# Layer 0 between two scans: normalisation ahead of z, depthwise and delta work moved up in the engines' orders

## The chip, the cores and the metric

One core of a Trainium2 chip runs the whole network. The engines have instruction streams of their own and meet only through semaphores: TensorE (PE in the rows), VectorE (DVE), ScalarE (ACT), GpSimd (POOL), and SyncE (SP), which issues the DMAs. The metric is the device time of one execution in microseconds, as the median of several runs.

## The reference, cut to what matters

The network has four layers; the change touches layer 0 alone. Its input is four images of 64 x 64 positions with 128 channels. For each image the right half of the channels goes through this (the left half goes through two 3x3 convolutions and joins at the end):

```python
right = silu(bn(conv1x1(right, cv1_w)))
xh, z = split(einsum('bhwd,ed->bhwe', right, in_proj_w))
xh    = silu(depthwise_conv3x3(xh, dw_w) + dw_b)
xs    = [xh by rows, xh by columns, and both reversed]        # four directions
delta = softplus(einsum(x_proj then dt_w) + dt_b);  B, C = x_proj rows
h_t   = exp(delta_t * A) * h_(t-1) + delta_t * u_t * B_t      # scan over 4096 positions
y     = sum over the 16 states of h * C, plus D * xs, summed over the directions
y     = (y - mean) / sqrt(var + 1e-5) * ln_g + ln_b           # over the channels
xr    = silu(bn(conv1x1(einsum(y * silu(z), out_proj_w), cv_w)))
out   = silu(bn(conv1x1(concat(left, xr), cv3_w))) + x
```

The products of `out_proj_w` with `cv_w` and of `x_proj` with `dt_w` are formed once at the start.

## The kernel before, in words

`layer0` lays channels on the 128 partitions and positions along the free axis. A loop over the four images has three stages. The chunks spoken of are 512 positions (eight image rows), eight to an image; the scans work on 1024 positions.

**Front.** TensorE runs `right(g)` (cv1) and `left(g)` (cv2) for four groups of 1024 positions and `in_xh(g)`; ScalarE takes them (`take_right`, L644; `take_left`, L650; `take_xh`, a copy into the padded image PH, L657). The depthwise convolution of chunk j is two taps on TensorE (`depthwise(j)`, L469, into PSUM) and seven on VectorE (L1013), of which the first reads PSUM and the other six read PH and XH, both in SBUF. ScalarE applies SiLU (`take_dw(j)`, L682 and L683, into XC and XH). GpSimd normalises the left half (`norm0`, L942). Once chunks 0 and 1 are through, TensorE forms delta's argument (`halves(WDT...)`, L367 with WDT), ScalarE works out the parts of softplus (L695 to L719), GpSimd adds them and forms delta and delta times u (L911, L916, L922, L927), and delta is split in three bfloat16 parts, `high_part`, `middle`, `low_part` (ScalarE L731, L735, L739; the last two after a matmul). SyncE brings each part into the stack S, sends delta times u to DRAM (`store_du`), and loads it broadcast over the states (`load_dub`, L280); GpSimd multiplies each load by B (`times_b`, L931). SyncE stores XH in four parts (`store_xh`, L285); VectorE's first scan waits for all four, as the scans overwrite XH.

**Scans.** Sixteen steps with sixteen scans each (VectorE L1041), with products by C, and sums over states on TensorE (L426). They begin when the stores of XH have landed, when the first exponentials are there (L747) and the first product with B.

**Tail.** When the last sum is out (`take_y`, L765), TensorE forms z in eight matmuls through two banks (L591) and ScalarE takes them with SiLU (L868). Beside it VectorE adds YB to YA, four chunks (L1056). Then, for g = 0 and 1 with four chunks each: centring (L597), squares (L873), mean of the squares (L601), Ln and Exp (L877, L880), the product with ln_g and 1/sqrt (L1064), and the one with z (L1068). The additions of group 1 stand behind group 0's products in VectorE's order. `xr(g)` (L607, taken at L886) and `out(g)` (L614, taken at L893) and the sum with the input (L1076) follow, and the results are stored. ScalarE loads a table before z (SiLU), before the squares (Ln and Exp) and before `take_xr` (SiLU).

All orders are written out by hand; each engine runs its own in order. A matmul of 32-bit operands shows as two passes in the rows. The waits that the text speaks of:

```python
pe.wait_ge(dw_up, b * NCH + 2)                 # two chunks of XH through SiLU
halves(WDT[:, 0:P], XH[:, 0:CL]).then_inc(arg_mm, 1)
depthwise(3)
```

Of the kernel before, what the change touches and what calls it, by code (L numbers as in the profile page):

```python
# [5 lines left out]
ALU = mybir.AluOpType  # L6
# [86 lines left out]
def layer0(nc, xT, pack, sel, x1):  # L93

    with ExitStack() as ctx:
# [134 lines left out]

        def rows_for(j):
            return min(j // 2 * 2 + (2 if j % 2 == 0 else 4), NCH)
# [19 lines left out]
        def _(sp):  # L252
# [8 lines left out]
            def image(b, more):  # L261
# [25 lines left out]
                sp.wait_ge(dw_up, b * NCH + 4)  # L287
                store_xh(0)
                store_xh(1)
# [10 lines left out]
                sp.wait_ge(dw_up, (b + 1) * NCH)  # L300
                store_xh(2)
# [49 lines left out]
        def _(pe):  # L351
# [10 lines left out]
            with pe.Fori(0, NB) as b:  # L362
# [97 lines left out]
                def depthwise(j):  # L460
# [3 lines left out]
                    if j < 2:  # L464
                        pe.wait_ge(r_up, b * NGR + j + 5)
                    else:
                        pe.wait_ge(dw_acc, (b * NCH + j - 2) * DWV + 1)
                    for t in range(DWV, 9):
                        ins = nc.tensor.matmul(PS[:, j % 2, :], w("dw_pe", (t - DWV) * P, P), tap(j, t),  # L469
                                               start=(t == DWV), stop=(t == 8))  # L470
# [39 lines left out]
                for g in (0, 1, 2):  # L510
                    right(g)
                in_xh(0)
                right(3)
                in_xh(1)
                depthwise(0)
                left(0)
                left(1)
                in_xh(2)
                depthwise(1)
                left(2)  # L520
                left(3)
                in_xh(3)
                depthwise(2)
# [7 lines left out]
                depthwise(5)  # L531
                pe.wait_ge(bb_up, s0 + 1)
                rows_c(0, XH[:, 0:CL])
                depthwise(6)
                c1(1)
                depthwise(7)
                pe.wait_ge(cb_up, s0 + 1)
                middle(s0)
                low_part(s0)

# [47 lines left out]
                for g in range(NGR):  # L588
                    for odd in range(2):
                        pe.wait_ge(z_up, (b * NGR + g) * 2 + odd + 1)  # L590
                        nc.tensor.matmul(PS[:, odd, :], w("in_z", odd * P, P), AB[:, 1 - odd, g * CH:(g + 1) * CH],  # L591
                                         start=True, stop=True).then_inc(z_mm, 1)
                pe.wait_ge(z_up, (b + 1) * NCH + 2)
                for g in range(2):
                    for i in range(4):
                        pe.wait_ge(ln_dve, b * 16 + g * 8 + i + 1)
                        nc.tensor.matmul(PS[:, i, :], w("center"), YA[:, (4 * g + i) * CH:(4 * g + i + 1) * CH],  # L597
                                         start=True, stop=True).then_inc(ln_pe, 1)
                    for i in range(4):
                        pe.wait_ge(ln_act, b * 24 + g * 12 + i + 1)  # L600
                        nc.tensor.matmul(PS[:, 4 + i, :], w("ones"), H[:, i * CH:(i + 1) * CH],  # L601
                                         start=True, stop=True).then_inc(ln_pe, 1)
                def xr(g):
                    pe.wait_ge(ln_dve, (b + 1) * 16)
# [20 lines left out]
        def _(act):  # L625
# [12 lines left out]
            with act.Fori(0, NB) as b:  # L638
# [130 lines left out]
                take_right(1)  # L769
                take_right(2)  # L770
                take_xh(0)
                take_right(3)
                take_xh(1)
                take_left(0)
                take_left(1)
                take_xh(2)
                take_left(2)
                take_left(3)
                take_xh(3)
# [16 lines left out]
                take_c(0, s0)  # L796
                begin_ya(0)
                take_c1(0, 2)
                take_dw(4)
                begin_ya(1)  # L800
                high_part(s0)
                begin_ya(2)
                take_dw(5)
                middle(s0)
                begin_ya(3)
                take_c1(1, 3)
                take_dw(6)
                low_part(s0)
                begin_ya(4)
                begin_ya(5)  # L810
                begin_ya(6)
                take_dw(7)
                nc.scalar.preload_act_table_set(EXP_LN)
                begin_ya(7)
                exp_a(0, 0, b * UNITS)
                exp_a(0, 1, b * UNITS + 1)

# [1762 lines left out]
```

## Time and profile before

| what | us |
|---|---|
| median of 3 runs | 7036.9 (7023.29 to 7044.16) |
| profiled execution | 7022.78 |
| its span, first to last instruction | 7021.0 |
| layer 0 | the first 4210 of them |
| VectorE busy over the span | 5256.4 (75%) |
| TensorE | 5096.6 (73%) |
| GpSimd | 4055.2 (58%) |
| ScalarE | 3585.2 (51%) |

The busy shares are means over stages with different limits, so they don't tell what a change in one stage is worth. For that one reads the timeline of the stage: which instruction starts after an idle time, what ended that time (the releaser in brackets), and whether the engine is full from there on. Where equal rows follow each other without a gap they are merged, with their count and their time from the first start to the last end. TensorE's clock has two levels, 1.2 and 2.4 GHz; the granted clock of a stretch is given as a share of the higher.

### The profile page before, as it was taken

What the parts mean: (1) busy time and instruction counts of PE and PEld (TensorE: products, weight loads), DVE (VectorE), ACT (ScalarE), POOL (GpSimd) and SP (SyncE); (2) the same over time, 40 slices, a digit from 0 to 9 for tenths busy, and PEclk for the clock granted to TensorE, in tenths of its full rate; (3) what the DMA queues carried; (4) which work ended last, traced back from release to release, by engine and by line L of the source; (5) the groups of instructions that cost most, each with busy time, mean ns of one, the idle gap of its engine ahead of it and who ended that gap; (6) DMA issues with size and microseconds to landing.
All of it is one profiled execution on the core that took longest, in us unless ns stands there. A gap on an engine that the chain in (4) does not pass through costs nothing. (4 is left out here: it accounts for less than half of the span.)

```text
span 7021.0 us, 68695 instructions
## 1 busy us (share of the span) xinstructions
PE 5096.6 (73%) x17990; PEld 2144.5 (31%) x17990; DVE 5256.4 (75%) x4668; ACT 3585.2 (51%) x6117; POOL 4055.2 (58%) x2153
## 2 busy tenths in 40 slices
PE   6666656666666666666666657787789899899789
PEld 2221112221112221112221113344444433444468
DVE  7999987999988999978999975555556522799421
ACT  5666656666656666656665654435521165322430
POOL 5889955989855988856988942010045500567200
PEclk8887878888878888878988778888889999999875
DMA  5777755777755777745777741000000000000024
GB/s 156 183 177 178 179 137 147 178 175 183 182 134 144 179 179 182 183 132 141 184 180 182 183 119 45 0 6 1 0 7 0 10 0 0 1 0 0 15 79 148
DMA packets 222662, 756.69 MB, mean 108 GB/s; under 512 B 32896, under 2 KB 33024, under 8 KB 219264
## 3 DMA queue, kind: packets, MB, share of 16 engines
q1 hardware_dynamic: 222336, 753.09, 41.8%
q8 instruction: 113, 1.85, 0.1%
q14 instruction: 213, 1.74, 0.1%
HBM read 633.42 MB, written 67.11 MB: 100 GB/s over the span
## 5 line engine op out<-in xcount | busy, mean ns | idle before, releaser
L931 POOL TENSOR_TENSOR l_R<-l_R 128x1024 f32<-128x1024 f32 x1024 | 2392.5, 2357 | 333.5 <-DMA l_R<-l_du 296.6
L1041 DVE TENSOR_TENSOR_SCAN l_PS<-l_PS,l_HL,l_R 128x1024 f32<-128x1024 f32 x896 | 2107.4, 2352 | 189.4 <-ACT l_PS L747 116.7
L396 PE MATMUL l_PS<-l_S,l_SEL 96*128 96x512 bf16 x2048 | 754.0, 457 | 1381.0 <-ACT l_HL L760 1247.7
L747 ACT ACTIVATE l_PS<-l_PS,l_A 128x512 f32<-128x512 f32 x2048 | 1268.5, 658 | 871.8 <-PE l_PS L396 871.7
L1047 DVE TENSOR_TENSOR l_R<-l_PS,l_R 128x1024 f32<-128x1024 f32 x896 | 1097.4, 1225 | 31.0
L396 PEld LDWEIGHTS l_PS<-l_S,l_SEL 96*128 96x128 bf16 x2048 | 137.1, 103 | 2169.1 <-ACT l_HL L760 1912.7
L426 PE MATMUL l_PS<-l_R,l_W 128*32 128x512 f32 x4096 | 611.8, 724 | 19.7 <-DVE l_R L1047 19.6
L367 PE MATMUL l_PS<-l_R,l_W 128*128 128x512 f32 x1024 | 587.9, 704 | 12.4 <-ACT l_MID L735 9.6
L1734 POOL TENSOR_TENSOR l2f_H<-l2f_PR 128x512 f32<-128x512 f32 x128 | 161.8, 1264 | 713.4 <-DVE l2f_PR L1817 707.8
L2047 POOL TENSOR_TENSOR l3a_H<-l3a_SQ 128x512 f32<-128x512 f32 x128 | 274.7, 2146 | 458.6 <-DVE l3a_SQ L2147 458.6
L760 ACT COPY l_HL<-l_PS 128x1 f32<-128x1 f32 x896 | 144.3, 161 | 462.3 <-DVE l_R L1047 460.0
L935 POOL TENSOR_TENSOR l_R<-l_R 128x1024 f32<-128x1024 f32 x128 | 301.0, 2352 | 95.6 <-ACT l_HL L760 95.3
L2023 ACT ACTIVATE l3a_RST<-l3a_PS 128x512 f32<-128x512 f32 x256 | 152.9, 597 | 390.9 <-PE l3a_PS L1957 380.9
L1274 POOL TENSOR_TENSOR l_AB<-l_T,l_SG 128x256 f32<-128x256 f32 x128 | 93.3, 729 | 372.8 <-ACT l_SG L1251 364.9
L367 PEld LDWEIGHTS l_PS<-l_R,l_W 128*128 128x128 f32 x1024 | 234.1, 229 | 233.3 <-issue 191.5
L1041 DVE TENSOR_TENSOR_SCAN l_R<-l_PS,l_HL,l_R 128x1024 f32<-128x1024 f32 x128 | 299.8, 2342 | 0.0
L1964 PE MATMUL l3a_PS<-l3a_SC,l3a_W 128*128 128x512 f32 x512 | 244.7, 600 | 17.0 <-DVE l3a_SC L2141 14.9
L1690 PE MATMUL l2f_PS<-l2f_W,l2f_XN 128*128 128x512 f32 x512 | 252.0, 618 | 0.0
L1957 PE MATMUL l3a_PS<-l3a_W,l3a_XS 128*128 128x512 f32 x512 | 248.4, 609 | 0.7 <-DVE l3a_RT L2081 0.7
L1817 DVE TENSOR_TENSOR l2f_PR<-l2f_PS,l2f_GATE 128x1024 f32<-128x1024 f32 x128 | 156.7, 1224 | 121.6 <-PE l2f_PS L1690 120.0
L1937 PE MATMUL l3a_PS<-l3a_XN,l3a_W 128*128 x512 | 239.8, 609 | 4.0 <-DVE l3a_XN L1122 4.0
L426 PEld LDWEIGHTS l_PS<-l_R,l_W 128*32 128x32 f32 x4096 | 121.3, 124 | 365.4 <-issue 363.9
(347 smaller groups left out, 8930.4 us busy)
## 6 DMA issues: line engine op xcount, KB each, us to landing
l_R<-l_du SPq DMA_DIRECT2D x1024, 512.0 KB, 6.4
l_du<-l_R SPq DMA_DIRECT2D x64, 512.0 KB, 2.9
l_R<-l_u SPq DMA_DIRECT2D x56, 512.0 KB, 9.7
l_R<-xT SPq DMA_DIRECT2D x8, 2048.0 KB, 7.9
l_u<-l_R SPq DMA_DIRECT2D x32, 512.0 KB, 4.3
l_S<-l_HI SPq DMA_DIRECT2D x256, 64.0 KB, 2.3
l_S<-l_MID SPq DMA_DIRECT2D x256, 64.0 KB, 5.5
l_S<-l_LO SPq DMA_DIRECT2D x256, 64.0 KB, 6.0
```

What stands on the lines that cost most here:

```text
L367: ins = nc.tensor.matmul(PS[:, out + h, :], weights, tile[:, h * CH:(h + 1) * CH], start=start, stop=stop)
L396: nc.tensor.matmul(PS[:, 2 * (n % 2) + h, :], SEL[0:96, r * P:(r + 1) * P], S[:, k % 2, q, h * CH:(h + 1) * CH], start=True, stop=True).th ...
L426: ins = nc.tensor.matmul(PS[32 * q:32 * q + 32, Y_BANK + h, :], w("sum8", 32 * r, 32), HC[n % HCRING][:, h * CH:(h + 1) * CH], start=m == ...
L747: ins = nc.scalar.activation(bank, bank, ACT.Exp, scale=A[:, k * NG + g:k * NG + g + 1])
L931: nc.gpsimd.tensor_tensor(DBU[n % BRING], DUB[n % DRING], BB[k % 2], ALU.mult).then_inc(dbu_up, 1)
L935: nc.gpsimd.tensor_tensor(HC[n % HCRING], HC[n % HCRING], CB[k % 2], ALU.mult).then_inc(hp_up, 1)
L1041: nc.vector.tensor_tensor_scan(to[:, ::turn], h[:, ::turn], DBU[n % BRING][:, ::turn], HL[:, k * NG + g:k * NG + g + 1], ALU.mult, ALU.add ...
L1047: nc.vector.tensor_tensor(HC[n % HCRING], h, CB[k % 2], ALU.mult).then_inc(hc_up, 1)
L1690: ins = nc.tensor.matmul(PS[:, (t % 2) * 2 + half, :], tile(t), w("experts", half * CH, CH), start=True, stop=True)
L1957: nc.tensor.matmul(PS[:, half, :], XS[:, t // 4 % 2, (t % 4) * P:(t % 4 + 1) * P], w("v", half * CH, CH), start=True, stop=True).then_inc( ...
L1964: ins = nc.tensor.matmul(PS[:, W_BANK[t % 2] + half, :], w("downto" if t % 2 else "upto"), V[:, t % 2, 4 * half:4 * half + 4, :].rearrange ...
L2047: nc.gpsimd.tensor_tensor(H1[:, :, :], Y[:, 0:4, :], Y[:, 4:8, :], ALU.add).then_inc(h1_up, 1)
```

## The change

It has two parts.

**Between scans and output.** The normalisation comes first and z behind it. VectorE does all eight additions in a row, then the eight products with ln_g (straight into YA, one for each chunk, from banks 0 to 7), then the eight products with z. TensorE's order is centring of group 0, means of group 0, centring of group 1 (into banks 4 to 7), means of group 1 (into banks 0 to 3), then z, through four banks instead of two. `xr(g)` waits for all of z and for the chunks of its own group, not for all of YA. ScalarE loads one table, ahead of z's SiLU.

**In the front.** Depthwise groups stand earlier in TensorE's order (chunk 0 right behind `in_xh(0)`, into banks 6 and 7 for chunks 0 and 1), `take_xh` earlier in ScalarE's; `high_part`, `middle` and `low_part` and the matmuls for them stand one or more chunks earlier; `begin_ya` and `c1(1)` stand later. SyncE stores part 0 of XH after two chunks, and part 1 with parts 2 and 3 after all eight.

```diff
...
+def dw_bank(j):
+    return F_BANK + j if j < 2 else j % 2
 def rows_for(j):
...
         def store_xh(c):
...
-        sp.wait_ge(dw_up, b * NCH + 4)
+        sp.wait_ge(dw_up, b * NCH + 2)
         store_xh(0)
-        store_xh(1)
         sp.wait_ge(hi_up, s0 + 1)
...
         sp.wait_ge(lo_up, s0 + 2)
...
         sp.wait_ge(dw_up, (b + 1) * NCH)
+        store_xh(1)
         store_xh(2)
         store_xh(3)
...
-            if j < 2:
-                pe.wait_ge(r_up, b * NGR + j + 5)
-            else:
+            if 2 <= j < 4:
+                pe.wait_ge(r_up, (b + 1) * NGR + 2)
+            if j >= 4:
...
-                ins = nc.tensor.matmul(PS[:, j % 2, :], w("dw_pe", (t - DWV) * P, P), tap(j, t),
+                ins = nc.tensor.matmul(PS[:, dw_bank(j), :], w("dw_pe", (t - DWV) * P, P), tap(j, t),
...
-        for g in (0, 1, 2):
-            right(g)
+        right(0)
+        right(1)
         in_xh(0)
+        depthwise(0)
+        right(2)
+        in_xh(1)
         right(3)
-        in_xh(1)
-        depthwise(0)
+        depthwise(1)
+        in_xh(2)
         left(0)
         left(1)
-        in_xh(2)
-        depthwise(1)
+        depthwise(2)
+        in_xh(3)
         left(2)
         left(3)
-        in_xh(3)
-        depthwise(2)
...
         depthwise(3)
...
         pe.wait_ge(xb_up, s0 + 1)
         rows_b(0, XH[:, 0:CL])
         depthwise(4)
-        depthwise(5)
         pe.wait_ge(bb_up, s0 + 1)
         rows_c(0, XH[:, 0:CL])
-        depthwise(6)
-        c1(1)
-        depthwise(7)
+        depthwise(5)
         pe.wait_ge(cb_up, s0 + 1)
         middle(s0)
+        depthwise(6)
         low_part(s0)
+        depthwise(7)
+        c1(1)
...
-        for g in range(NGR):
-            for odd in range(2):
-                pe.wait_ge(z_up, (b * NGR + g) * 2 + odd + 1)
-                nc.tensor.matmul(PS[:, odd, :], w("in_z", odd * P, P), AB[:, 1 - odd, g * CH:(g + 1) * CH],
-                                 start=True, stop=True).then_inc(z_mm, 1)
-        pe.wait_ge(z_up, (b + 1) * NCH + 2)
-        for g in range(2):
+        def centred(g):
...
-                pe.wait_ge(ln_dve, b * 16 + g * 8 + i + 1)
-                nc.tensor.matmul(PS[:, i, :], w("center"), YA[:, (4 * g + i) * CH:(4 * g + i + 1) * CH],
+                pe.wait_ge(ln_dve, b * 16 + g * 4 + i + 1)
+                if g:
+                    pe.wait_ge(ln_act, b * 24 + 4 + 2 * i + 1)
+                nc.tensor.matmul(PS[:, 4 * g + i, :], w("center"), YA[:, (4 * g + i) * CH:(4 * g + i + 1) * CH],
...
+        def meaned(g):
...
-                nc.tensor.matmul(PS[:, 4 + i, :], w("ones"), H[:, i * CH:(i + 1) * CH],
+                if g:
+                    pe.wait_ge(ln_w, b * 8 + i + 1)
+                nc.tensor.matmul(PS[:, 4 - 4 * g + i, :], w("ones"), H[:, i * CH:(i + 1) * CH],
...
+        def in_z(n):
+            if n < 4:
+                pe.wait_ge(ln_act, b * 24 + 16 + 2 * n + 1)
+            else:
+                pe.wait_ge(z_up, b * NCH + n - 4 + 3)
+            g, odd = divmod(n, 2)
+            nc.tensor.matmul(PS[:, n % 4, :], w("in_z", odd * P, P), AB[:, 1 - odd, g * CH:(g + 1) * CH],
+                             start=True, stop=True).then_inc(z_mm, 1)
+        centred(0)
+        meaned(0)
+        centred(1)
+        meaned(1)
+        for n in range(NCH):
+            in_z(n)
         def xr(g):
-            pe.wait_ge(ln_dve, (b + 1) * 16)
+            pe.wait_ge(z_up, (b + 1) * NCH + 2)
+            pe.wait_ge(ln_dve, b * 16 + 8 + 2 * g + 2)
...
         nc.scalar.preload_act_table_set(SILU)
         take_right(0)
         take_right(1)
+        take_xh(0)
         take_right(2)
-        take_xh(0)
+        take_xh(1)
         take_right(3)
-        take_xh(1)
+        take_xh(2)
         take_left(0)
         take_left(1)
-        take_xh(2)
+        take_xh(3)
         take_left(2)
         take_left(3)
-        take_xh(3)
         take_dw(0)
         take_dw(1)
         nc.scalar.preload_act_table_set(EXP_LN)
...
         take_dw(2)
         take_dw(3)
         take_c(0, s0)
+        high_part(s0)
+        take_c1(0, 2)
         begin_ya(0)
-        take_c1(0, 2)
         take_dw(4)
+        middle(s0)
         begin_ya(1)
-        high_part(s0)
+        take_dw(5)
+        low_part(s0)
         begin_ya(2)
-        take_dw(5)
-        middle(s0)
         begin_ya(3)
+        take_dw(6)
+        begin_ya(4)
         take_c1(1, 3)
-        take_dw(6)
-        low_part(s0)
-        begin_ya(4)
         begin_ya(5)
-        begin_ya(6)
         take_dw(7)
         nc.scalar.preload_act_table_set(EXP_LN)
-        begin_ya(7)
         exp_a(0, 0, b * UNITS)
         exp_a(0, 1, b * UNITS + 1)
+        begin_ya(6)
+        begin_ya(7)
...
         def step(c, k, first, last):
...
         take_y(NDIR - 1, NC - 1, s0 + STEPS - 1)
...
-        nc.scalar.preload_act_table_set(SILU)
-        act.wait_ge(x_out, (b * NGR + 1) * 16)
-        for g in range(NGR):
-            for odd in range(2):
-                act.wait_ge(z_mm, (b * NGR + g) * 2 + odd + 1)
-                nc.scalar.activation(parity(Z, g, odd), rows(PS[:, odd, :]), ACT.Silu).then_inc(z_up, 1)
-        nc.scalar.preload_act_table_set(EXP_LN)
...
-                nc.scalar.activation(H[:, i * CH:(i + 1) * CH], PS[:, i, :],
+                nc.scalar.activation(H[:, i * CH:(i + 1) * CH], PS[:, 4 * g + i, :],
...
-                nc.scalar.activation(H[:, (4 + i) * CH:(5 + i) * CH], PS[:, 4 + i, :], ACT.Ln,
+                nc.scalar.activation(H[:, (4 + i) * CH:(5 + i) * CH], PS[:, 4 - 4 * g + i, :], ACT.Ln,
...
         nc.scalar.preload_act_table_set(SILU)
+        act.wait_ge(x_out, (b * NGR + 1) * 16)
+        for n in range(NCH):
+            g, odd = divmod(n, 2)
+            act.wait_ge(z_mm, b * NCH + n + 1)
+            nc.scalar.activation(parity(Z, g, odd), rows(PS[:, n % 4, :]), ACT.Silu).then_inc(z_up, 1)
         def take_xr(g):
...
-                nc.vector.scalar_tensor_tensor(acc, tap(j, t), w("dw", t, 1), acc if t else rows(PS[:, j % 2, :]),
+                nc.vector.scalar_tensor_tensor(acc, tap(j, t), w("dw", t, 1), acc if t else rows(PS[:, dw_bank(j), :]),
...
-        for g in range(2):
-            for i in range(4):
-                j = 4 * g + i
-                yj = YA[:, j * CH:(j + 1) * CH]
-                nc.vector.tensor_tensor(yj.rearrange("p (h w) -> p h w", w=IMG),
-                                        yj.rearrange("p (h w) -> p h w", w=IMG),
-                                        YBv[:, j * ROWS:(j + 1) * ROWS, :], ALU.add).then_inc(ln_dve, 1)
-            for i in range(4):
-                j = 4 * g + i
-                yj = YA[:, j * CH:(j + 1) * CH]
-                dve.wait_ge(ln_act, b * 24 + g * 12 + 4 + 2 * i + 2)
-                dve.wait_ge(ln_pe, b * 16 + g * 8 + 4 + i + 1)
-                nc.vector.scalar_tensor_tensor(H[:, (4 + i) * CH:(5 + i) * CH], PS[:, i, :], w("ln_g"),
-                                               H[:, (4 + i) * CH:(5 + i) * CH], ALU.mult,
-                                               ALU.mult).then_inc(ln_w, 1)
-                dve.wait_ge(ln_w, b * 8 + g * 4 + i + 1)
-                nc.vector.scalar_tensor_tensor(yj, H[:, (4 + i) * CH:(5 + i) * CH], w("ln_b"),
-                                               Z[:, j * CH:(j + 1) * CH], ALU.add,
-                                               ALU.mult).then_inc(ln_dve, 1)
+        for j in range(NCH):
+            yj = YA[:, j * CH:(j + 1) * CH]
+            nc.vector.tensor_tensor(rows(yj), rows(yj), YBv[:, j * ROWS:(j + 1) * ROWS, :],
+                                    ALU.add).then_inc(ln_dve, 1)
+        for j in range(NCH):
+            g, i = divmod(j, 4)
+            dve.wait_ge(ln_act, b * 24 + g * 12 + 4 + 2 * i + 2)
+            dve.wait_ge(ln_pe, b * 16 + g * 8 + 4 + i + 1)
+            nc.vector.scalar_tensor_tensor(YA[:, j * CH:(j + 1) * CH], PS[:, j, :], w("ln_g"),
+                                           H[:, (4 + i) * CH:(5 + i) * CH], ALU.mult,
+                                           ALU.mult).then_inc(ln_w, 1)
+        for j in range(NCH):
+            yj = YA[:, j * CH:(j + 1) * CH]
+            dve.wait_ge(ln_w, b * 8 + j + 1)
+            dve.wait_ge(z_up, b * NCH + j // 2 * 2 + 4)
+            nc.vector.scalar_tensor_tensor(yj, yj, w("ln_b"), Z[:, j * CH:(j + 1) * CH], ALU.add,
+                                           ALU.mult).then_inc(ln_dve, 1)
...
```

## Rows read from the trace of the kernel before

**Rows 1.** Busy time of each engine in tail, front and scans of image 1.

```profile
core 0: us, PE busy (x) PEld busy (x) DVE busy (x) ACT busy (x) POOL busy (x), PEclk, DMA share, GB/s
...
1012.25:1064.05 51.80, 37.34 (x80) 13.21 (x80) 24.71 (x32) 35.35 (x51) 0.00 (x0) 0.90 0.18 72
...
1064.05:1142.48 78.43, 59.66 (x134) 21.74 (x134) 56.16 (x62) 54.83 (x68) 25.79 (x15) 0.83 0.25 76
...
1142.48:2056.74 914.26, 574.72 (x2050) 171.32 (x2050) 862.35 (x480) 551.15 (x977) 801.51 (x345) 0.82 0.73 180
```

**Rows 2.** Timeline of the tail: start, us, engine, line, operation, count [idle before, releaser].

```profile
1012.27 3.95 DVE L1056 TENSOR_TENSOR l_YA<-l_YA,l_YB 128x512 f32<-128x512 f32 x4 [4.48 <-ACT l_YB L765]
...
1020.50 3.70 PE L597 MATMUL l_PS<-l_YA,l_W 128*128 128x512 f32 x8 [0.69 <-ACT l_R L868]
...
1025.09 0.69 ACT L877 ACTIVATE l_R<-l_PS,l_W 128x512 f32<-128x512 f32 x1 [0.26 <-PE l_PS L601]
...
1029.53 0.63 ACT L880 ACTIVATE l_R<-l_R 128x512 f32<-128x512 f32 x1
...
1033.35 5.95 PE L597 MATMUL l_PS<-l_YA,l_W 128*128 128x512 f32 x8 [5.72 <-DVE l_YA L1056]
...
1040.19 0.69 ACT L877 ACTIVATE l_R<-l_PS,l_W 128x512 f32<-128x512 f32 x1 [0.26 <-PE l_PS L601]
...
1045.28 1.28 ACT L882 ACT_TABLE_LOAD   x1
...
1047.51 3.10 PE L607 MATMUL l_PS<-l_YA,l_WCV 128*64 128x512 f32 x8 [4.78 <-DVE l_YA L1068]
...
1048.94 3.27 ACT L886 ACTIVATE l_AB<-l_PS,l_W 64x512 f32<-64x512 f32 x4 [2.38 <-PE l_PS L607]
```

**Rows 3.** Instructions of the tail by line: busy, mean ns, idle before.

```profile
L873 ACT ACTIVATE l_R<-l_PS 128x512 f32<-128x512 f32 x8 | 4.8, 597 | 8.1 <-PE l_PS L597 8.1
```

**Rows 4.** Timeline of the front's start.

```profile
1069.72 3.12 PE L449 MATMUL l_PS<-l_AB,l_W 128*128 128x512 f32 x4
...
1077.60 0.75 DVE L1013 SCALAR_TENSOR_TENSOR l_R<-l_R,l_W,l_PS 128x512 f32<-128x512 f32 x1 [9.16 <-PE l_PS L469]
...
1081.10 1.88 PE L469 MATMUL l_PS<-l_R,l_W 128*128 128x512 f32 x4
...
1082.91 1.94 PE L442 MATMUL l_PS<-l_R,l_W 128*64 128x512 f32 x8
...
1084.78 1.98 PE L449 MATMUL l_PS<-l_AB,l_W 128*128 128x512 f32 x4
```

**Rows 5.** Timeline of the front's middle, the wait before chunk 3.

```profile
1091.49 1.18 ACT L682 ACTIVATE l_R<-l_R,l_W 128x512 f32<-128x512 f32 x1 [2.54 <-DVE l_R L1013]
...
1093.21 3.78 PE L367 MATMUL l_PS<-l_R,l_WDT 128*128 128x512 f32 x4 [4.73 <-ACT l_R L683]
...
1100.05 0.75 DVE L1013 SCALAR_TENSOR_TENSOR l_R<-l_R,l_W,l_PS 128x512 f32<-128x512 f32 x1 [3.21 <-PE l_PS L469]
```

**Rows 6.** Timeline of VectorE's taps, and of GpSimd's first times_b.

```profile
1110.20 8.00 DVE L1013 SCALAR_TENSOR_TENSOR l_R<-l_R,l_W 128x512 f32<-128x512 f32 x6
...
1124.28 4.69 DVE L1013 SCALAR_TENSOR_TENSOR l_R<-l_R,l_W 128x512 f32<-128x512 f32 x6
...
1129.66 6.68 DVE L1013 SCALAR_TENSOR_TENSOR l_R<-l_R,l_W 128x512 f32<-128x512 f32 x6
...
1133.45 2.34 POOL L931 TENSOR_TENSOR l_R<-l_R 128x1024 f32<-128x1024 f32 x1 [18.96 <-DMA l_R<-l_du]
```

**Rows 7.** Timeline of the front's end; GB/s by microsecond from 1110.

```profile
1128.87 1.85 SPq L280 DMA_DIRECT2D l_R<-l_du  x3
...
1138.06 0.80 SPq L285 DMA_DIRECT2D l_u<-l_R  x2
...
1142.48 2.36 DVE L1041 TENSOR_TENSOR_SCAN l_PS<-l_PS,l_HL,l_R 128x1024 f32<-128x1024 f32 x1 [6.06 <-DMA l_u<-l_R]
...
GB/s 0 0 0 283 401 365 0 0 0 0 0 0 59 80 123 381 143 66 121 76 287 229 229 213 234 233 219 168 80 397 406 410 406 406 401 410 401 328 299 233
```

## The prediction

> **What bounds the kernel now.** I began with the stretches of layer 0 [rows 1]. An image is three stages: a front (projections, depthwise convolution, first delta) of 78.4 us, the sixteen scan steps of 914 us, a tail (z, normalisation, output) of 51.8 us. The change touches front and tail alone; the scans have the same work in the same order, with VectorE busy 862 of 914 us, so they move as a block. In front and tail no engine is full (VectorE 24.7 of 51.8 us in the tail, 56.2 of 78.4 in the front): chains of waits set them, and front and tail follow each other with nothing beside them. So a microsecond won or lost on one of these chains counts once per image, four times in all. I then read the timeline of the tail [rows 2, 3], of the front's start [rows 4], of the wait in its middle [rows 5], of VectorE's taps beside GpSimd [rows 6] and of the front's end [rows 7]. Image 1 (the second of four) stands for all.
>
> **The tail now.** The last sum is out at 1012.27. z takes TensorE and ScalarE until 1020.5. VectorE has done four additions meanwhile, but the centring matmul waits for z's banks and starts at 1020.50 [rows 2]. Group 0 goes through square, mean, Ln, Exp; only when VectorE has finished its eight products does it add the next four chunks, so the second centring starts at 1033.35, on a clock at 1.2 GHz; the last Exp ends as the next table load starts, at 1045.28, VectorE makes its last products, xr starts at 1047.51 and ScalarE takes it at 1048.94. From there ScalarE is nearly full to the end, in both versions.
>
> **The tail after, step by step.** The additions run one after another at 0.97 us a chunk (3.95 us for four) [rows 2], so all eight are done by 1020.1 and the second group never waits for them. The first centring can start at 1012.27 + 1.0 = 1013.3. From first centring to first Ln the profile shows 4.59 us (1020.50 to 1025.09, full clock) and 6.84 us (1033.35 to 1040.19, mostly 1.2 GHz) [rows 2]. Here TensorE has idled some 2 us before and is paced by the additions (0.3 us more than at its own pace); I take the middle, first Ln at 1019.2, ends 1018.2 and 1020.1. Four pairs of Ln and Exp take 5.1 us (1025.09 to 1029.53 + 0.63) [rows 2]; group 1's centring lies beside them because it has banks of its own. Four squares at 0.60 follow [rows 3], 2.4 us, then four more pairs, 5.1. So the last Exp ends 12.6 us after the first Ln, at 1031.8, instead of 1045.28. Then one table load, 1.28 us (the row at 1045.28; of three loads in the tail two go) [rows 2], and eight SiLUs of z at about 0.6, 4.8 us, whose first four matmuls are long done; VectorE's last products run beside the SiLUs and are late for no xr. Then xr and its 1.43 us to ScalarE (1047.51 to 1048.94). Sum: 1031.8 + 1.3 + 4.8 + 1.4 = 1039.3 against 1048.94, **9.6 us less per image**, between 8.7 and 11.2 (late and early Ln; SiLUs overlapping by a tenth of a microsecond each). What is late next is ScalarE, which then holds the whole tail.
>
> **The front, its first half.** The first taps start now at 1077.60, after 9.16 us of idle VectorE; in_xh(0) starts at 1069.72, behind right(2) [rows 4]. After the change in_xh(0) starts at about 1067.8, its copies are done near 1072, depthwise(0)'s matmuls follow (about 2 us) and the taps begin near 1074.5, 3 us sooner. But this start isn't what the end waits for. VectorE waits again, 3.21 us, before chunk 3 (1100.05): its matmul stands on TensorE behind the matmul of delta (1093.21), which waits for ScalarE's SiLU of chunk 1 (started 1091.49, released by VectorE) [rows 5]. After the change that SiLU has another gate. TensorE now issues, from 1067.8 to the end of left(3), four in_xh (1.98), right(2), right(3) and four left at about 0.95, and three depthwise groups instead of two ahead of the last left, with one pause of 1 us for the first copies; two lefts are 1.87 us (1082.91 to 1084.78), a depthwise group 1.81 (1081.10 to 1082.91) [rows 4]. That is 4 x 1.85 + 2 x 0.9 + 2 x 1.87 + 3 x 1.8, some 18.4 us, plus 1.4 for the slow clock of the first in_xh, plus 1 to 1.5 of pauses: 1089.0. ScalarE takes left(3) until 1090.0 and then the SiLUs of chunks 0 and 1 (3.2 us for two): 1093.3, against 1093.2 now. So delta's matmul moves by +0.1 to +0.7, chunk 3 starts at 1100.3, and VectorE's idle time before it grows from 3.2 to about 7. The 3 us are eaten there. I book +0.3. (If TensorE kept 2.4 GHz over its pause of 4 us, the matmuls of delta and of chunk 3, 6.84 us to the tap, would take about 4: -2.8. The pause of 4.73 us ended at the low level, 3.78 us for four passes [rows 5], so I don't book it.)
>
> **The front, its second half.** From chunk 3 on VectorE has no gap, so its speed is the path. A tap chunk takes 4.69 + 0.7 = 5.39 us when GpSimd rests (1124.28), 8.00 us for its six later taps beside GpSimd's delta and delta times u (1110.20), and 6.68 beside a single times_b (1129.66, with GpSimd at 1133.45) [rows 6]: a GpSimd product of 2.34 us costs the taps 2.0. Chunks 3 and 4 keep their four such products. But the cast of the middle part moves from behind chunk 5 to behind chunk 4, one chunk or 5.4 us sooner, and with it the broadcast loads that SyncE issues at 1128.87 [rows 7], which come to 1123.5. They are 2.7 us apart on landing; the first times_b is 4.6 us behind the issue, so the three start at 1128.2, 1130.9 and 1133.6 instead of 1133.45, 1136.1 and 1138.9. VectorE ends its taps now at 1136.34 (1129.66 + 6.68) [rows 6]: one product hits them, two come after. After the change all three fall on chunks 6 and 7: 1134.3 without any, so 1140 with three. The cost is 1.35 (one of the two can meet the tap that reads PSUM) to 2.0 each, **+3.6**. That is the price of moving the casts up: nothing waits for the earlier products, since the first scan waits for a store.
>
> The store: after the last SiLU SyncE stores chunks of XH (1138.06, two) and the first scan starts at 1142.48, released by that DMA [rows 7]. The change puts a third store of 512 KB behind the same wait. The queues move 401 to 410 GB/s there (the slices from 1139 us on), so it adds 524288 B / 406 GB/s = 1.3 us; bounds 0 (hidden by a queue that is emptier than now) and 1.3. **+1.2.** U's load and the fourth broadcast stand behind it and shift with the scan. The matmuls of chunks 5 to 7 are ready 2 us or more before their taps, and c1(1), now last on TensorE, is taken by 1135, ahead of chunk 7's SiLU: both at nothing, hidden by the taps; if c1 were later than 1140 it would add its excess. The banks 6 and 7 for chunks 0 and 1 cost nothing, as only argument's matmul uses them, much later.
>
> Front: 0.3 + 3.6 + 1.2 = **+5.1 per image** (bounds -1 and +7).
>
> **A rule against the trace.** The taps slow by 2.0 us for a GpSimd product of 2.34 [rows 6]. The Trainium skill, "SBUF — State Buffer", section "Who interferes with whom", says that a VectorE instruction with two SBUF inputs contends with a GpSimd one that reads SBUF, and that the loser blocks fully; by it three products would cost 7.0 less the 2.3 of today, 4.7 us instead of 3.6, and the time would be 4 us more. The trace agrees in kind, with 2.0 of 2.34.
>
> **Sum.** 4 x (-9.6 + 5.1) = -18 us. The profiled execution took 7022.8 us (span 7021.0) and would take 7005; the median of the runs shown is 7036.9, so I forecast **7018 us**.
>
> **Rivals.** (a) The front doesn't lose: the delta chain comes sooner, because TensorE keeps its clock or the first copies are quick, or the broadcasts land behind chunk 7 as now. For it: 3 us of earlier taps. Against: the slow pair of matmuls behind the pause and the stretched chunk [rows 5, 6]. With the tail's -9.6 to -11 and the front at 0 to +1: 4 x -9.5, 6999 us. (b) The tail gains less: centring of both groups at 1.2 GHz (first Ln 1020.1, a second slow stretch 1.7 later), z's matmuls slow as well: -6.8, with the front at +5.1 -7 us in all, 7030. (c) Slower: TensorE's clock in the front. It is at the lower of its levels, 1.2 GHz, when in_xh(0) starts (3.12 us at 1069.72 for the four passes that take 1.98 at 1084.78) [rows 4] and rises under steady work. Depthwise(0) right behind in_xh(0) waits for two copies; if such pauses keep the clock low, the 18 us of matmuls up to left(3) stretch by up to as much again, and delta's matmul comes later by the same. From 4.5 us of stretch on the change loses; with 10 us it costs 4 x (10 + 5.1 - 9.6) = 22 us more than now, 7059. Against it: there is one pause of 1 us, and afterwards TensorE has work throughout.
>
> **How the numbers follow.** Forecast 0.53, (a) 0.24, (b) 0.16, (c) 0.07. The low end takes in (a), 6996; the high end the top of (b), 7035. About 0.3% (21 us) is what a measurement here tells from no change, and the forecast lies just inside: a third of its chance and nearly all of (a) lie beyond. Faster 0.41, same 0.52, slower 0.07.
>
> **What would show it.** The first take of xr 27 us behind the last sum instead of 36.7; VectorE's idle time before chunk 3 at 6 us or more; three stretched taps (2.7 us) in chunks 6 and 7; three stores ahead of the first scan, 5.6 us instead of 4.4 between them and it; fronts of about 83.5 us and tails of about 42. A front below 80 us, or a tail above 45, makes the sum wrong.

## The result and the profile after

The changed kernel took 6998.8 us (median of five, 6990.5 to 7003.9) beside 7036.2 for the kernel before: ratio 0.9945, 95% interval 0.9931 to 0.9960, a gain of 37 us. Measured once more, in another comparison, the ratio was 0.9958 (0.9945 to 0.9971), 28 us. Its profiled execution took 6991.7 us with a span of 6989.9, 31 us less than that of before.

Stage by stage, in one profiled execution of each kernel (image 0 is the first; a front runs from TensorE's first `right(0)` to the first scan, a tail from the first addition to the next image's `right(0)`, or for image 3 to VectorE's first instruction of the next layer, with a constant stretch of some 13 us in it), read from the timelines:

| us | fronts, images 0 to 3 | sum | tails, images 0 to 3 |
|---|---|---|---|
| before | 75.8, 78.4, 78.4, 78.3 | 310.9 | 51.8, 51.7, 52.6, 65.4 |
| after | 80.0, 80.3, 80.9, 83.7 | 324.9 | 40.0, 41.4, 43.1, 54.3 |

The tails give 42.7 us, the fronts take 14.0 of it back, and the sixteen scan steps of the four images add 3.6 (3665.1 to 3668.7) with the same instructions; over all profiles of this case that sum lies between 3663 and 3675 us, so 3.6 says nothing by itself. Layer 0 so ends 25.2 us sooner. The other 6 us of the profile lie in the later layers, which nobody touched: 2803.9 us in the profile before, 2797.9 after.

The stretches of image 1, tail and front, in the view of busy times (columns as in [rows 1], answering to its rows 2 and 3):

```profile
core 0: us, PE busy (x) PEld busy (x) DVE busy (x) ACT busy (x) POOL busy (x), PEclk, DMA share, GB/s
1017.65:1057.64 39.99, 33.05 (x80) 12.30 (x81) 24.54 (x32) 31.71 (x49) 0.00 (x0) 1.00 0.23 93
1057.64:1137.99 80.35, 57.09 (x134) 20.97 (x134) 56.27 (x63) 54.78 (x68) 26.46 (x15) 0.86 0.24 74
```

The granted clock in the tail is 1.00 where it was 0.90. The timeline of the tail, answering to [rows 2]:

```profile
1018.84 3.89 PE L598 MATMUL l_PS<-l_YA,l_W 128*128 128x512 f32 x8 [2.28 <-DVE l_YA L1076]
...
1023.63 0.69 ACT L893 ACTIVATE l_R<-l_PS,l_W 128x512 f32<-128x512 f32 x1 [0.26 <-PE l_PS L606]
...
1028.60 2.04 ACT L889 ACTIVATE l_R<-l_PS 128x512 f32<-128x512 f32 x4
...
1034.97 0.63 ACT L896 ACTIVATE l_R<-l_R 128x512 f32<-128x512 f32 x1
1035.62 1.28 ACT L898 ACT_TABLE_LOAD   x1
...
1041.30 0.60 ACT L903 ACTIVATE l_R<-l_PS 128x512 f32<-128x512 f32 x1 [0.26 <-PE l_PS L615]
...
1041.95 1.94 PE L630 MATMUL l_PS<-l_YA,l_WCV 128*64 128x512 f32 x8 [0.69 <-ACT l_R L903]
...
1043.08 3.15 ACT L908 ACTIVATE l_AB<-l_PS,l_W 64x512 f32<-64x512 f32 x4 [1.18 <-PE l_PS L630]
```

The centring starts 1.2 us behind the first addition and the first Ln follows 4.8 us later, at full clock. ScalarE then runs without a gap to 1040: the four squares of group 1 take 2.04 us, the last Exp ends at 1035.6, 18 us behind the first addition (33 before), and xr is taken 25.4 us behind it (36.7 before).

The timeline of the front, answering to [rows 4 to 7]:

```profile
1061.55 1.98 PE L453 MATMUL l_PS<-l_AB,l_W 128*128 128x512 f32 x4 [0.52 <-ACT l_AB L667]
...
1066.30 0.75 DVE L1035 SCALAR_TENSOR_TENSOR l_R<-l_R,l_W,l_PS 128x512 f32<-128x512 f32 x1 [4.24 <-PE l_PS L473]
...
1085.12 3.65 PE L371 MATMUL l_PS<-l_R,l_WDT 128*128 128x512 f32 x4 [3.99 <-ACT l_R L706]
1088.56 1.96 PE L473 MATMUL l_PS<-l_R,l_W 128*128 128x512 f32 x4
...
1090.62 0.75 DVE L1035 SCALAR_TENSOR_TENSOR l_R<-l_R,l_W,l_PS 128x512 f32<-128x512 f32 x1 [5.37 <-PE l_PS L473]
...
1099.14 0.75 DVE L1035 SCALAR_TENSOR_TENSOR l_R<-l_R,l_W,l_PS 128x512 f32<-128x512 f32 x1 [3.04 <-PE l_PS L473]
1099.92 9.14 DVE L1035 SCALAR_TENSOR_TENSOR l_R<-l_R,l_W 128x512 f32<-128x512 f32 x6
...
1109.75 4.69 DVE L1035 SCALAR_TENSOR_TENSOR l_R<-l_R,l_W 128x512 f32<-128x512 f32 x6
...
1115.13 6.86 DVE L1035 SCALAR_TENSOR_TENSOR l_R<-l_R,l_W 128x512 f32<-128x512 f32 x6
...
1119.10 2.35 POOL L953 TENSOR_TENSOR l_R<-l_R 128x1024 f32<-128x1024 f32 x1 [12.95 <-DMA l_R<-l_du]
1121.67 5.29 POOL L953 TENSOR_TENSOR l_R<-l_R 128x1024 f32<-128x1024 f32 x2 [0.23 <-DMA l_R<-l_du]
...
1121.92 0.73 DVE L1035 SCALAR_TENSOR_TENSOR l_R<-l_R,l_W,l_PS 128x512 f32<-128x512 f32 x1
1122.69 7.97 DVE L1035 SCALAR_TENSOR_TENSOR l_R<-l_R,l_W 128x512 f32<-128x512 f32 x6
...
1132.37 1.65 SPq L289 DMA_DIRECT2D l_u<-l_R  x3
...
1137.99 2.36 DVE L1063 TENSOR_TENSOR_SCAN l_PS<-l_PS,l_HL,l_R 128x1024 f32<-128x1024 f32 x1 [7.25 <-DMA l_u<-l_R]
```

Relative to the front's start (1064.06 before, 1057.64 after) the first taps come at 8.7 us instead of 13.5, chunk 3 at 33.0 instead of 36.0, and still the taps end at 73.0 instead of 72.3. The six later taps of chunks 6 and 7 take 6.86 and 7.97 us where 4.69 and 6.68 stood: all three products with B (GpSimd L953) lie beside them. From the last tap to the first scan it is 7.3 us in place of 6.1, with three stores. The front of image 1 so adds up: 3.0 us less to the start of chunk 3, 0.3 more for chunks 3 and 4 with the idle time between them, 3.5 more for chunks 6 and 7, 1.2 more for the third store, 1.9 in all (78.4 to 80.3).

### The profile page after: what moved, and what is told of

The parts are those of the page before. It is cut to its first block and busy times, and to the rows that moved or that the text cites. A ratio compares the mean times of both kernels' runs of the same rounds, so it can differ in the third digit from the quotient of the medians.

```text
span 6989.9 us, 68767 instructions
## 1 busy us (share of the span) xinstructions
PE 5084.7 (73%) x17990; PEld 2141.3 (31%) x17990; DVE 5261.8 (75%) x4668; ACT 3570.7 (51%) x6109; POOL 4058.7 (58%) x2153
## 5 line engine op out<-in xcount | busy, mean ns | idle before, releaser
L953 POOL TENSOR_TENSOR l_R<-l_R 128x1024 f32<-128x1024 f32 x1024 | 2393.8, 2358 | 334.9 <-DMA l_R<-l_du 280.7
L1069 DVE TENSOR_TENSOR l_R<-l_PS,l_R 128x1024 f32<-128x1024 f32 x896 | 1097.4, 1225 | 30.9
```

What stands on the lines that cost most here:

```text
L953: nc.gpsimd.tensor_tensor(DBU[n % BRING], DUB[n % DRING], BB[k % 2], ALU.mult).then_inc(dbu_up, 1)
L1069: nc.vector.tensor_tensor(HC[n % HCRING], h, CB[k % 2], ALU.mult).then_inc(hc_up, 1)
```

## Experiments

Two sets of questions: is the new front a loss by itself, and by what; and which part of the new tail is the gain. All ratios are to the kernel before, measured beside each. Where the fences below give an order in short form, with several calls on a line or with "...", they are cut from the edit.

**The two halves alone.** Tail alone is the kernel before with the hunks of the new tail, front alone the one with all other hunks:

```diff
 # tail alone
-for g in range(NGR): z; then for g in range(2): centre, square, mean, Ln, Exp
+centred(0); meaned(0); centred(1); meaned(1); then z (and VectorE, ScalarE alike)
 # front alone
-right(0..2), in_xh(0), right(3), in_xh(1), depthwise(0), ...
+right(0), right(1), in_xh(0), depthwise(0), right(2), ... (and ScalarE, SyncE alike)
```

> The kernel before with the new tail alone (additions first, normalisation ahead of z), the old front. Theory A, the new front loses: the profile after shows tails of 40.0, 41.4 and 43.1 us where before 51.8, 51.7 and 52.6 stood, some 10.7 us less per image, and fronts of 80.0, 80.4, 80.9 and 83.7 instead of 75.8, 78.4, 78.4 and 78.3, in all 14 us more. Then the new tail alone gives 7036 - 43 = 6993 us, some 6 to 14 us below the changed kernel. Rival B, the new tail is what lengthens the front (by the state in which it leaves TensorE's clock): the fronts here lie above 80 us as well, and the time is no better than the changed kernel's 6999.

> The kernel before with the new front alone, the old tail. Theory A: the front loses by itself, 3.5 us per image to two more GpSimd products beside the taps and 1.2 to the third store, and wins back 1 to 3 by delta's matmul: fronts of 80 to 83 us, the time 7036 + 14 = 7050. Rival B: the front by itself is a gain of 1 to 3 us per image (taps 5 us sooner), 7030, and only together with the new tail it loses.

Tail alone: 0.9921 (0.9907 to 0.9935), 54 us less. Front alone: 1.0028 (1.0018 to 1.0039), 22 us more than a median of 7026. The new front is a loss by itself, with fronts of 80.7, 79.6, 81.0 and 82.7 us (324.0 in all, against 310.9), 13 us; its first three tails are 55.3, 54.6 and 52.9, up to 3.5 longer than before with the same code, at a granted clock of 0.83 in that of image 1 instead of 0.90. All four tails add 8 us to the 13, so part of the 22 isn't the front's own cost. With the new tail alone the tails are 42.9, 42.9 and 40.0, and the old front even shortens, to 74.5, 77.0, 76.4 and 75.1 (303.0). So rival B falls: the new tail doesn't lengthen the front, here the old front is even 7.9 us shorter in sum. The place of that is the start of chunk 3 (32.5, 34.3, 34.2 and 32.7 us into the front, before 33.4, 36.0, 36.1 and 36.0, 7.8 in sum), and what moves it is TensorE's clock. In image 3 `in_xh(0)` takes 1.98 us instead of 3.10 and the taps begin 2.0 us sooner; in image 1 it is the pair of matmul groups behind the pause, here in its timeline, tail alone:

```profile
1084.89 3.45 PE L367 MATMUL l_PS<-l_R,l_WDT 128*128 128x512 f32 x4 [4.72 <-ACT l_R L701]
1088.18 1.88 PE L469 MATMUL l_PS<-l_R,l_W 128*128 128x512 f32 x4
```

The same matmuls took 3.78 and 3.16 us before, behind a pause of the same length (4.73) [rows 5]: here the clock is back at 2.4 GHz for chunk 3. The rest of these fronts evens out: in images 0 and 2 no product with B meets the taps, but the first scan then comes 7.5 and 7.6 us behind the last tap, not 6.1.

**The products beside the taps.** GpSimd waits for the last tap:

```diff
     delta_u(XH[:, 0:CL], s0)
+    pool.wait_ge(dw_acc, (b + 1) * NCH * DWV)
```

> The changed kernel, in which GpSimd waits for the last depthwise tap before its first product with B. Theory A, the products beside chunks 6 and 7 stretch the taps by 5.5 us (6.86 and 7.97 against 4.69 each) and the taps are the path: both chunks take 4.69 us, the front is 5.5 us shorter, and the three products (7 us) lie in the 7.3 us between last tap and first scan; 6999 - 22 = 6977. Rival C, the first scan would then wait for the products or for another chain, or the taps aren't the path: front shorter by less than 2 us, 6991 or more.

0.9918 (0.9905 to 0.9932), median 6972.0, where the changed kernel had 6998.8 and 6997.6. VectorE and GpSimd in the front of image 1:

```profile
1110.95 4.69 DVE L1036 SCALAR_TENSOR_TENSOR l_R<-l_R,l_W 128x512 f32<-128x512 f32 x6
...
1116.33 4.69 DVE L1036 SCALAR_TENSOR_TENSOR l_R<-l_R,l_W 128x512 f32<-128x512 f32 x6
...
1121.28 6.95 POOL L953 TENSOR_TENSOR l_R<-l_R 128x1024 f32<-128x1024 f32 x3 [19.32 <-DVE l_R L1036]
...
1128.36 2.36 DVE L1064 TENSOR_TENSOR_SCAN l_PS<-l_PS,l_HL,l_R 128x1024 f32<-128x1024 f32 x1 [7.27 <-POOL l_R L953]
```

Both chunks take 4.69 us, the taps end 67.0 us into this front, and the three products fit between them and the scan, which still comes 7.3 us behind the last tap, now released by the third product where the third store released it before. The fronts sum to 301.4, 23.5 us under the changed kernel's: theory A's 22. Chunks 6 and 7 have 21.6 of them, the start of chunk 3 has 2.0.

**The casts put back.** The same from the other side: delta's casts, their matmuls and c1(1) at their old places, the rest as changed; measured beside the changed kernel itself.

```diff
-depthwise(4); rows_c; depthwise(5); middle(s0); depthwise(6); low_part(s0); depthwise(7); c1(1)
+depthwise(4); depthwise(5); rows_c; depthwise(6); c1(1); depthwise(7); middle(s0); low_part(s0)
 # and ScalarE's high_part, middle, low_part, take_c1(1), begin_ya at their old places
```

> The changed kernel with delta's casts, their matmuls and c1(1) at their places of before, on TensorE and on ScalarE; everything else as changed. Theory A: the broadcasts are issued one chunk later, so one product with B meets the taps instead of three, and the taps end 3.5 us sooner per image, 69 to 70 us into the front instead of 73; the time 14 us below the changed kernel measured beside it. Rival F: moving the casts brought something too (the stack S or the first exponential sooner), and the front is shorter by less than 1 us or longer, the times the same.

> The changed kernel itself, beside the one with the casts put back. The first comparison gave 0.9945 of the kernel before; theory A expects 0.994 to 0.996 here, with fronts of 80 to 84 us and tails of 40 to 43.

Casts back 0.9936 (0.9925 to 0.9948), changed kernel 0.9958 (0.9945 to 0.9971); medians 6981.4 and 6997.6, 16 us apart, fronts 310.7 and 326.6 in sum, also 16. Of these, 12.8 us are the taps of chunks 6 and 7, 3.2 per image; another 2.7 are the start of chunk 3, which moves with the clock. With everything else as changed, moving the casts up brought nothing and cost 3.2 us per image. VectorE and GpSimd with the casts back:

```profile
1114.46 4.69 DVE L1035 SCALAR_TENSOR_TENSOR l_R<-l_R,l_W 128x512 f32<-128x512 f32 x6
...
1119.84 6.87 DVE L1035 SCALAR_TENSOR_TENSOR l_R<-l_R,l_W 128x512 f32<-128x512 f32 x6
...
1123.83 7.40 POOL L953 TENSOR_TENSOR l_R<-l_R 128x1024 f32<-128x1024 f32 x3 [18.35 <-DMA l_R<-l_du]
```

Only chunk 7 is stretched, by the first of the three.

**The third store.** Part 1 of XH stored behind chunk 3 again:

```diff
     store_xh(0)
+    sp.wait_ge(dw_up, b * NCH + 4)
+    store_xh(1)
```

> The changed kernel with the second part of XH stored after four chunks, as before, not behind all eight. Theory A: from the last SiLU to the first scan 1.2 us less per image (last tap to first scan 7.3 us becomes 6.1), 6999 - 5 = 6994. Rival: the third store is hidden, the distance stays at 7.3 and the time at 6999.

0.9952 (0.9938 to 0.9965), 6988.9: the ratio lies between the changed kernel's two, so the times alone decide nothing. The timelines do: from the last tap to the first scan 6.0 us in all four images, where the changed kernel has 7.3 in all four.

**Which part of the tail.** The kernel before with all additions first on VectorE; z stays ahead and centring keeps its four banks:

```diff
 for g in range(2):
     for i in range(4): ...YA + YB...
-    for i in range(4): ...products...
+for g in range(2):
+    for i in range(4): ...products...
 # TensorE, g = 1: wait for ln_w i+1 (the bank is free); ScalarE, g = 1: Ln waits for the product that read H
```

> The kernel before, in which VectorE alone is reordered: all eight additions ahead of the products; z stays ahead of the normalisation and centring keeps banks 0 to 3. Theory A, the second group's wait for its additions (1033.35 instead of about 1027.5) was the larger part of the tail's loss: the second group starts when the first product has freed its bank, the last Exp ends near 1037.5 instead of 1045.3, the tail is 7 to 8 us shorter than the 51.8 of before, leaving 3 us for z's new place and its two table loads; 30 us less in all. Rival: the new place of z is the larger part, and the tail shortens by less than 4 us here, 15 us in all.

0.9949 (0.9935 to 0.9962), 7026.8 to 6989.0. The first three tails are 45.8, 46.5 and 45.8 us, 6.0 less on average: the larger part of the gain, if less than theory A's 7 to 8. Another 4.5 come with the rest of the new tail, that is z's new place, two table loads less and own banks for group 1's centring; no run takes these three apart. TensorE and ScalarE in the tail of image 1:

```profile
1023.26 1.02 PE L599 MATMUL l_PS<-l_YA,l_W 128*128 128x512 f32 x2
1024.62 1.10 PE L599 MATMUL l_PS<-l_YA,l_W 128*128 128x512 f32 x2 [0.33 <-DVE l_R L1069]
...
1034.59 1.28 ACT L886 ACT_TABLE_LOAD   x1
```

Group 1's centring now starts 15.2 us behind the first addition (1008.06) instead of 21.1, from its second chunk on released by the product that frees its bank (L1069), and the last Exp ends 26.5 us behind it instead of 33.0.

The fronts are 4.0 us shorter in sum, without an edit, and they show what the taps' end alone is worth. In images 0, 1 and 3 no product with B meets chunk 7 and the taps end 2 us sooner, yet these fronts are only 0.2 to 0.5 us shorter. VectorE and SyncE in image 1:

```profile
1119.47 4.69 DVE L1017 SCALAR_TENSOR_TENSOR l_R<-l_R,l_W 128x512 f32<-128x512 f32 x6
...
1121.80 2.45 SPq L270 DMA_DIRECT2D l_S<-l_LO  x4
...
1125.88 0.80 SPq L285 DMA_DIRECT2D l_u<-l_R  x2
...
1132.06 2.36 DVE L1045 TENSOR_TENSOR_SCAN l_PS<-l_PS,l_HL,l_R 128x1024 f32<-128x1024 f32 x1 [7.83 <-DMA l_u<-l_R]
```

The low part of delta is issued only 4.1 us ahead of the stores (6.1 before), it lands up to 5.2 us behind the last tap (3.1 before), the stores land behind it, and the scan comes 7.9 us behind the last tap instead of 6.1. So at the casts' old place the taps are the front's limit only by a few tenths of a microsecond: end them sooner, and delta's transfers with the stores behind them decide. This is read from the timeline; no run moves the casts alone in this kernel.

**VectorE's wait before chunk 3.** Depthwise(3) ahead of TensorE's wait for the SiLU of chunk 1, in the changed kernel:

```diff
+depthwise(3)
 pe.wait_ge(dw_up, b * NCH + 2)
 halves(WDT[:, 0:P], XH[:, 0:CL]).then_inc(arg_mm, 1)
-depthwise(3)
```

> The changed kernel with chunk 3's depthwise matmuls ahead of TensorE's wait for delta's argument. VectorE's idle time of 5.4 us before chunk 3 goes. Theory A: it turns up before chunk 4, whose matmuls stand behind c1(0) and B's rows: VectorE waits there 6 us instead of 3, the front is only 1.8 us shorter (the depthwise group no longer stands between argument and c1), 7 us in all. Rival D: this wait was what set the taps' end, and the front is 5 us shorter, 20 us in all.

0.9942 (0.9928 to 0.9955): 6991.7, which the times alone don't tell from the changed kernel (0.9945 and 0.9958); fronts 317.5 in sum, 7.4 under those of after. VectorE in image 1:

```profile
1089.92 4.69 DVE L1035 SCALAR_TENSOR_TENSOR l_R<-l_R,l_W 128x512 f32<-128x512 f32 x6
1099.69 0.75 DVE L1035 SCALAR_TENSOR_TENSOR l_R<-l_R,l_W,l_PS 128x512 f32<-128x512 f32 x1 [5.08 <-PE l_PS L473]
1100.47 10.55 DVE L1035 SCALAR_TENSOR_TENSOR l_R<-l_R,l_W 128x512 f32<-128x512 f32 x6
...
1122.48 9.94 DVE L1035 SCALAR_TENSOR_TENSOR l_R<-l_R,l_W 128x512 f32<-128x512 f32 x6
```

The idle time of 5.4 us before chunk 3 is gone, and before chunk 4 it is 5.1 instead of 3.0 us: of 8.4 us of waiting 3.3 are removed, the rest has moved. The six later taps of chunk 4 pay for part of that: 10.55 us instead of 9.14, as three of the four products for delta lie beside them, and the idle time no longer takes in a part of them. So the taps end 72.1 us into this front instead of 73.0. All three products with B fall on chunk 7.

**All together.** The changed kernel with the gate, the early store, and TensorE's order repaired so that chunks 3 and 4 have their matmuls in time:

```diff
+depthwise(3)
 wait dw_up; delta's argument
-depthwise(3); c1(0); rows_b; depthwise(4)
+depthwise(4); rows_b; c1(0)
```

> The changed kernel with four edits: GpSimd's products with B wait for the last tap, the second part of XH is stored after four chunks, and on TensorE chunk 3's matmuls stand ahead of the wait for the argument, chunk 4's right behind the argument, c1(0) behind B's rows. Theory A: VectorE has no wait left between the first tap and the last but for the matmuls of its first chunks, so the taps end 8 x 5.4 us plus some 9 of contention after their start, 61 to 63 us into the front instead of 73, and the front is 67 to 69 us instead of 80 to 84: 6999 - 50 = 6949. Rival E: ScalarE's chain (delta's parts, SiLU of the late chunks) becomes the bound and the taps' end brings no more than the gate and the store do, fronts of 72 to 74 us, 6970.

0.9890 (0.9875 to 0.9905), 6950.4 against 7026.8: the fastest version here, 1.1% under the kernel before. The fronts are 70.2, 70.8, 69.1 and 71.8 us, some 2 more than expected. VectorE and ScalarE in image 1:

```profile
1081.79 0.75 DVE L1037 SCALAR_TENSOR_TENSOR l_R<-l_R,l_W,l_PS 128x512 f32<-128x512 f32 x1
...
1092.16 0.75 DVE L1037 SCALAR_TENSOR_TENSOR l_R<-l_R,l_W,l_PS 128x512 f32<-128x512 f32 x1 [2.90 <-PE l_PS L474]
...
1102.18 0.75 DVE L1037 SCALAR_TENSOR_TENSOR l_R<-l_R,l_W,l_PS 128x512 f32<-128x512 f32 x1 [1.76 <-PE l_PS L474]
...
1108.35 4.69 DVE L1037 SCALAR_TENSOR_TENSOR l_R<-l_R,l_W 128x512 f32<-128x512 f32 x6
...
1113.84 1.16 ACT L706 ACTIVATE l_R<-l_R,l_W 128x512 f32<-128x512 f32 x1
...
1119.85 2.36 DVE L1065 TENSOR_TENSOR_SCAN l_PS<-l_PS,l_HL,l_R 128x1024 f32<-128x1024 f32 x1 [6.73 <-DMA l_u<-l_R]
```

VectorE now waits for the matmuls of chunks 5 and 6, which stand behind those that wait for ScalarE (B's and C's rows, the middle part): 4.7 us here, 0.6 to 1.5 in the other images. And the SiLU of chunk 7 starts 0.8 us behind the last tap instead of at once, as ScalarE still has other work (L686, L712), so the scan comes 6.8 us behind the last tap and not 6.0 as with the early store alone. That is rival E in part: ScalarE's chain takes some 2 of the 13 us that a front was to gain. The time of 6950 agrees with the expected 6949 better than its terms do: the fronts are 43 us shorter in sum than in the changed kernel, and 67 to 69 us for each would have made it some 53.

## Why the prediction was right or wrong

**The result.** 6998.8 lies in the range (6996 to 7035), near its low end, and is the time of rival (a). The likeliest case, 7018 and no difference to be told, was not what came: the gain was 37 us in one comparison and 28 in the other, both clear of noise, where 18 was forecast. (By its own sum the forecast is 7036.9 - 18 = 7019.)

**The tail: mechanism right, a little undersized.** Forecast 9.6 us per image, bounds 8.7 and 11.2; measured 11.8, 10.2, 9.5 and 11.1, the first beyond its bounds. I took the first Ln between the two clock levels; it came 6.0 us behind the first addition in image 1 instead of 6.9. Four squares took 2.04 us, not 2.4, and the eight SiLUs 5.0 us. What I hadn't sized is the end: from the take of xr to the next front 14.6 us instead of 15.1. The additions alone bring 6.0, the rest of the new tail 4.5.

**The front's first half: wrong.** I booked +0.3 and held a gain of 2.8 for unlikely. Chunk 3 starts 3.0, 2.2 us sooner and 0.8 later in images 1 to 3. The step that failed is the clock: I carried 1.2 GHz over from the rows of before to in_xh(0) (3.12 us) and to the pair behind the pause (3.78 and 3.16). In image 1 in_xh(0) took 1.98 us, delta's matmul came 27.5 us into the front instead of 29.2, and chunk 3's matmuls took 1.96. In this image the granted clock was at 1.00 up to the front's start, with TensorE busy for 33.1 of the tail's 40.0 us. In image 3 it went the other way: in_xh(0) took 3.78 us, and there the front is 5.4 us longer, as forecast (5.1). It isn't steady either: in the second profile of the changed kernel chunk 3 starts at 36.1, 36.8 and 33.3 in images 1 to 3. So the level is a matter of place and image, and the range should have taken in both levels with like chances. Nor is the new order shown to gain anything here: against the tail alone, which keeps the old one, the four chunks 3 start 3.1 us later in sum in one profile of the changed kernel and 5.1 in the other; against the kernel before, the front alone starts them 5.2 us sooner. The new first half wasn't run by itself. The growth of VectorE's idle time before chunk 3, from 3.2 to 5.4 us (6.3 and 6.1 in images 2 and 3), was foreseen (as some 7); that chunk 4 would wait 3.0 us too, was not. In that gap lies part of GpSimd's products for delta, which so cost the taps less.

**The front's second half: right in size, with one reason too broad.** Forecast +3.6 for the two more products beside the taps; the two stretched chunks show 6.86 + 7.97 - 2 x 4.69 = 5.45 us against 1.99 before, +3.5, and the casts put back give 3.2 per image in the same two chunks. Forecast +1.2 for the third store; 7.3 - 6.1 = 1.2, and undone by itself 1.3. "Nothing waits for the earlier products" held for the products: held back to the last tap, they end with the third store and cost nothing. It isn't true of the transfers that moved with them. With the additions first and the casts at their old place, the stores landed behind the low part, and 2 us at the taps' end brought 0.2 to 0.5. Whether the gate would gain as much with the casts put back was not run. Behind the stretched taps stands the section "Who interferes with whom" of the Trainium skill's "SBUF — State Buffer": two SBUF inputs on VectorE contend with a GpSimd instruction that reads SBUF, and one SBUF input doesn't. The trace agrees: beside GpSimd's products the first tap of a chunk, which reads PSUM and one SBUF tile, keeps its 0.73 to 0.75 us, and only the six others stretch. An estimate by that section's exclusive lock would be a product's full 2.35 us for each; three cost 5.45 here, 1.8 each, and the measurement decides. Single taps of chunk 7 take up to 2.7 us instead of 0.75, and the products beside them up to 2.8 instead of 2.35, so GpSimd waits too.

**The sum.** For layer 0 forecast 4 x (-9.6 + 5.1) = -18, measured -42.7 + 14.0 + 3.6 = -25. The rest, 6 us in the profiled pair and more in the medians, isn't in the stages that changed. The later layers take 2796 to 2800 us in the ten profiles of the other kernels and 2803.9 in the only one of before; whether that is chance, or a state that layer 0 leaves, no run here tells apart.

**The rivals.** (a) has the measured time, but by luck for the most part. Of its reasons the clock came in some images, the broadcasts landed early as forecast, and its front of 0 to +1 us was +3.5 on average; its 38 us in layer 0 were 25, and the rest came from the later layers and the spread of the medians. (b), a slow tail, shows in none: the smallest gain was 9.5. (c), the clock kept low in the front, came only in image 3 and small: in_xh(0) took 3.78 us instead of 3.10 and chunk 3 started 0.8 us later, where (c) needed 4.5; in images 1 and 2 the clock moved the other way.

## What to carry to other kernels

Ask of a step that is moved up who waits for it, and what else its engine or queue then does: nobody waited for the products with B, and beside the taps they took VectorE's time through contention, 3.2 us per image. But "nobody waits" holds only for as long as the path in front stays as long: with taps that ended 2 us sooner and late casts, the stores and the first scan waited for delta's transfers. An earlier start of a long chain is worth only what the next gate lets through: the taps began 4.9 us sooner and ended 0.7 later, and with one gate removed most of the wait stood at the next. And the clock level of a matmul behind a pause, read from rows of before, is a bound and not a value: it can be the other one after any change of timing, even in code that isn't touched.

## What the runs showed of the hardware that I had not expected

The place at which TensorE's granted clock comes back moves against the work. Its matmuls for delta and for chunk 3 took 3.78 and 3.16 us behind a pause of 4.73 us in the kernel before, and 3.45 and 1.88 behind one of 4.72 with the tail alone changed. With `in_xh(0)` at the higher level in image 3 besides, that made most of 7.8 us over four fronts. It isn't shown that the new tail is the cause: with all of it in place chunk 3 still starts 36 us or later in 6 of 18 fronts (images 1 to 3 of six profiles), and with the old tail and the new front at 32.8, 34.2 and 35.7. This spread of 3 to 4 us per front is as large as the effects that were sought. The changed kernel's two profiles differ by 9.6 us in layer 0 (the next layer's first VectorE instruction at 4192.0 and 4201.6), though in sum the fronts have only 1.6 of them, the tails 4.8 and the scan steps 3.1: stages without any edit between the two spread as well.
